# The selector and region products of the first attention layer, issued as 32x128 tiles in place of pairs of 32x64 tiles

## The edit

The two tiles of 32x64 that stand beside each other in the array's columns, with the same moving operand, become one tile of 32x128. `scores` and `bounds` then issue 8 instead of 16 of these matmuls for each image. The moving operand, the columns written, the banks and the order of accumulation stay. The semaphores are raised by the same number of instructions (four, one for each row group).

```diff
                 for o in range(CT):
-                    for e in range(2):
-                        for r in range(QUADS):
-                            at = r * 512 + o * TOKENS
-                            last = nc.tensor.matmul(G[e * WTOK:(e + 1) * WTOK, at:at + TOKENS], pick[own_rows(r), 2 * o + e, :],
-                                                    ct[own_rows(r), :], start=False, stop=True,
-                                                    tile_position=(r * COL, e * WTOK), skip_group_check=True)
-                            if o == CT - 1 and e == 1:
-                                last.then_inc(s_ready, 1)
+                    for r in range(QUADS):
+                        at = r * 512 + o * TOKENS
+                        last = nc.tensor.matmul(G[:, at:at + TOKENS],
+                                                pick[own_rows(r), 2 * o:2 * o + 2, :].rearrange("p e k -> p (e k)"),
+                                                ct[own_rows(r), :], start=False, stop=True,
+                                                tile_position=(r * COL, 0), skip_group_check=True)
+                        if o == CT - 1:
+                            last.then_inc(s_ready, 1)
...
                 for t in range(TT):
-                    for ww in range(2):
-                        for r in range(QUADS):
-                            at = r * 512 + t * TOKENS
-                            last = nc.tensor.matmul(G[ww * WTOK:(ww + 1) * WTOK, at:at + TOKENS],
-                                                    region_queries[own_rows(r), win(2 * t + ww)], region_keys[own_rows(r), :, :],
-                                                    start=False, stop=True, tile_position=(r * COL, ww * WTOK),
-                                                    skip_group_check=True)
-                            if t == TT - 1 and ww == 1:
-                                last.then_inc(max_ready, 1)
+                    for r in range(QUADS):
+                        at = r * 512 + t * TOKENS
+                        last = nc.tensor.matmul(G[:, at:at + TOKENS], region_queries[own_rows(r), t * P:(t + 1) * P],
+                                                region_keys[own_rows(r), :, :], start=False, stop=True,
+                                                tile_position=(r * COL, 0), skip_group_check=True)
+                        if t == TT - 1:
+                            last.then_inc(max_ready, 1)
```

## The program it belongs to

```python
qn = q / max(norm(q), 1e-12);  kn = k / max(norm(k), 1e-12)
logits = einsum('bhnd,bhmd->bhnm', qn, kn) * exp(min(logit_scale, log(100)))
logits = logits + 16 * sigmoid(bias)               # a bias for each head and relative position
logits = where(mask, -inf, logits)                 # windows that wrap around the image edge
o = einsum('bhnm,bhmd->bhnd', softmax(logits), v)
x = x + roll(o @ Wo.T + bo)
x = x + L1_conv(group_norm(x))                     # second layer: masked attention over 512 tokens
```

## Where the time went without the edit

| | before |
|---|---|
| median of 3 runs | 1199.47 us |
| the profiled execution's own time | 1193.8 us |
| its span | 1192.1 us, mean granted clock 0.983 |
| TensorE busy | 1144.6 us (96%), 21406 matmul records |
| weight loads busy | 836.2 us (70%) |
| VectorE / ScalarE / GpSimd busy | 947.2 (79%) / 638.6 (54%) / 208.6 us (18%) |
| chain that ended last, by engine | PE 86%, DVE 7%, issue 4% |
| of it line 387 / 411 | 4% / 3% |

### Profiler output for the unedited kernel

One profiled execution on the slowest core, in us unless ns is written; L12 is line 12 of the kernel. 1 busy time (PEld: TensorE's weight loads), 2 busy tenths in 40 slices (PEclk: granted clock), 3 DMA queues, 4 the chain that ended last, 5 costly groups with the idle time before them and its releaser, 6 DMA issues.

```text
span 1192.1 us, 50874 instructions
## 1 busy us (share of the span) xinstructions
PE 1144.6 (96%) x21406; PEld 836.2 (70%) x21406; DVE 947.2 (79%) x1704; ACT 638.6 (54%) x1051; POOL 208.6 (18%) x271
## 2 busy tenths in 40 slices
PE   6999999999999999998999999999999999999994
PEld 2777777777777777776667777777777777777762
DVE  4588888888888888876697878778787878787863
ACT  3365566666666665553555555555555555555550
POOL 1001111111111111011222222221222212122220
PEclk9799999999999999999999999999999999999997
DMA  2100000000000000000122222222313222222223
GB/s 86 57 17 21 22 18 18 18 18 18 18 18 18 18 18 4 4 4 1 29 47 64 46 62 50 57 59 48 65 44 69 41 66 44 64 45 62 45 67 77
DMA packets 180189, 46.04 MB, mean 39 GB/s; under 512 B 146308, under 2 KB 179350, under 8 KB 180118
## 3 DMA queue, kind: packets, MB, share of 16 engines
q1 hardware_dynamic: 175840, 43.62, 15.6%
q10 hardware_dynamic: 4280, 1.40, 0.5%
HBM read 27.56 MB, written 17.30 MB: 38 GB/s over the span
## 4 chain that ended last, share of the span: by engine, by line
PE 86%; DVE 7%; issue 4%; DMA 1%; ACT 1%; SPq 1%; ACTq 0%; DVEq 0%
PE psG L1109 14%; PE psA L491 10%; PE psA L1151 7%; PE psG L1131 6%; PE psE L1209 5%; PE psA L1170 5%; PE psA L430 5%; PE psE L444 5%; PE psA L1184 4%; PE psG L387 4%; PE psG L411 3%; DVE stack L1436 3%; PE psA L455 3%; PE psE L465 3%; DVE stack L1431 3%
## 5 line engine op out<-in xcount | busy, mean ns | idle before, releaser
L1405 DVE TENSOR_REDUCE cm<-psG 128x4 f32<-128x1024 f32 (+1 forms) x192 | 235.0, 1224 | 116.8 <-PE psG L1131 116.8
L1267 ACT ACTIVATE probs<-psG 128x1024 f32<-128x1024 f32 x192 | 196.2, 1023 | 128.2 <-PE psG L1109 127.8
L1109 PE MATMUL psG<-stack 32*128 32x256 f32 (+1 forms) x2048 | 218.3, 341 | 7.1 <-DVE cm L1405 6.5
L1484 POOL TENSOR_SCALAR_AFFINE_SELECT probs<-probs 128x1024 f32<-128x1024 f32 x128 | 139.2, 1099 | 471.8 <-ACT probs L1267 471.7
L1118 PE MATMUL psG<-stack 32*128 32x256 f32 (+1 forms) x2048 | 219.6, 341 | 0.4 <-issue 0.4
L1109 PEld LDWEIGHTS psG<-stack 32*128 32x128 f32 x2048 | 149.8, 185 | 64.2 <-DVE cm L1405 27.6
L1118 PEld LDWEIGHTS psG<-stack 32*128 32x128 f32 x2048 | 149.6, 185 | 2.8 <-issue 2.1
L892 POOL TENSOR_TENSOR X<-X,probs 128x96 f32 (+5 forms) x128 | 64.1, 529 | 482.9 <-ACT probs L622 482.9
L491 PE MATMUL psA<-probs,xh 128*128 128x512 f32 x256 | 129.8, 633 | 2.4 <-ACT xh L655 1.7
L1170 PE MATMUL psA<-xh,wqk 128*128 128x256 f32 x512 | 121.0, 380 | 0.0
L1431 DVE RECIPROCAL stack<-stack 128x128 f32<-128x128 f32 x128 | 115.7, 929 | 4.5 <-DMA stack<-totals 4.5
(11 more groups left out here) (146 smaller groups left out, 1893.6 us busy)
## 6 DMA issues: line engine op xcount, KB each, us to landing
X<-in_xr SPq DMA_DIRECT2D x32, 256.0 KB, 2.7
stack<-scratch_heads SPq DMA_DIRECT2D x32, 256.0 KB
stack<-totals SPq DMA_DIRECT2D x64, 128.0 KB
out<-X SPq DMA_DIRECT2D x32, 256.0 KB, 3.1
scratch_heads<-stack SPq DMA_DIRECT2D x126, 64.0 KB
totals<-stack SPq DMA_DIRECT2D x126, 4.0 KB
probs<-in_wqk ACTq DMA_DIRECT2D x1, 512.0 KB, 4.6
wqk<-in_wqk SPq DMA_DIRECT2D x1, 512.0 KB, 3.8
```

The source lines that it names most:

```text
L1109: last = nc.tensor.matmul(G[:, to:to + b.size], km[i.k][own_rows(r), o, e, b.keys_of(o) * P:(b.keys_of(o) + 1) * P], qm[i.k][own_rows(r), ...
L1267: nc.scalar.activation(weights[i.k][:, b.weights_at:b.weights_at + 1024], G[:, base:base + 1024], ACT.Exp).then_inc(exp_done, 1)
L1405: nc.vector.reduce_max(slots, scores, AX_X).then_inc(max_done, 1)
L1484: nc.gpsimd.affine_select(out=diagonal, in_=diagonal, compare_op=ALU.is_ge, fill=0.0, base=0, pattern=[[0, QUADS], [0, 2], [sign, P]], cha ...
```

## A guess before measuring

TensorE's own queue was taken to bound the kernel; no time from the removed matmuls, plus 5.5 us for 64 new tile-shape changes (6 us, at most 13, fewer instructions perhaps returning some), gave 1205 us, range 1195 to 1215 us.

## Measured

New time over old: 1.0388, so slower.

The changed kernel takes 1242.24 us (median of 10 runs, 1239.65 to 1246.70), the kernel before on the same chip 1194.22 us (10 runs). The ratio, taken over the runs and not from the two medians, is 1.0388, with a 95% interval of [1.0351, 1.0425]: slower by 3.9%. The profiled execution took 1245.85 us, with a span of 1243.7 us, 51.6 us more than before, at a mean granted clock of 0.970 instead of 0.983.

What follows compares the result with a forecast made beforehand.

Steps and rivals of the forecast that it cites:

- That four wide tiles go together, so that eight take as long as sixteen narrow ones: In the changed layer-one stages: four bfloat16 32x128 tiles take 0.11 us together, eight 0.22 us, as long as the sixteen now.
- The reading of layer two: Layer two's float32 32x128 tiles, four row groups, two records each, were read as going every 0.22 us, 0.11 us a pass.
- That the change of tile form costs 0.10 us a stage, 6 us in all, at most 13: In two stages of 32 images, 64 new changes from 32x64 to 32x128: 0.10 us each, 6 us; at most 0.20, 13 us.
- That fewer instructions could at most give something back: At TensorE's issue of the sixteen matmuls, about 0.014 us each: fewer instructions may give back some of the tile-change cost.
- The second 0.10 us: In layer two, the last step before the next tile change also takes 0.32 instead of 0.22 us: 0.20 for both sides.
- That what a stage of TensorE gains or loses, the kernel gains or loses: From 60 to 540 us TensorE is busy for 470.89 of 480 us, so its stage gains or losses are the kernel's.
- The rival that named 41 us: In 64 changed stages, wide tiles run one at a time: 64 x 0.64 = 41 us added; no own chance, over 2% slower 0.06.

## Afterwards

### Why the prediction was wrong

The main cause: the change shortened and moved the code of TensorE's loop over the images of layer one, so that its instructions no longer stayed loaded. Ten iterations that repeat the loop's code needed no load before and now load 45 blocks of 16 KB. TensorE stands idle in each reload for two pauses of 1.9 to 2.6 us and some shorter ones, and each of the ten pauses begins within 0.5 us of the start of a load. The ten iterations grew from 298.6 to 350.2 us, and these 51.6 us are the whole difference of the spans. With 144 instructions added ahead of the loop, and the wide tiles kept, the kernel took 1197.17 us (ratio 1.0037); with 112 added to the kernel before, without any wide tile, it took 1292.24 us (ratio 1.0834).

How the 51.6 us divide, from the iterations: the wide stages cost 10 x 0.44 = 4.4 us. Five iterations with a reload took 195.7 us instead of 5 x 30.3 = 151.5, 44.2 us more. The five between them took 154.5 us, 3.0 us more, but these are times from branch to branch. Counted from the first record of `scores` to the same one in the next iteration, the five between took 151.9 us, so that nearly all of the loss lies in the five with a reload. Of the 44.2 us, the waits are the larger part: the one long iteration whose granted clock stayed at 1.00 took 36.6 us, 6.3 above 30.3. Five times that is 31.5 us. The remaining 12.7 us go with the clock, which in the other four was at half for part of the time. Their idle time was no longer: 5.8 us in the longest (42.5 us, mean clock 0.84) and 5.3 us in one of 38.9 us (0.91), against 5.7 us at full clock. What grew was TensorE's busy time, 36.66 and 33.58 us against 30.96 us. The division supposes that the five reloads are alike, and no run was made for it alone.

**That four wide tiles go together, so that eight take as long as sixteen narrow ones.** Right in its outcome. Eight take 0.33 us in the chain, of which 0.22 us is two waves; one at a time would be about 0.86 us. With the wide tiles in `scores` alone, an iteration costs 0.2 us more and not the 1.3 us of two stages at 0.64. The reading of layer two behind it was off by a factor of two, though. These are two lines of the kernel before, start, length and what, for one step of the 32x128 matmuls there:

```profile
803.64 0.38 PE L1109 MATMUL psG<-stack 32*128 32x256 f32 x2
803.66 0.38 PE L1118 MATMUL psG<-stack 32*128 32x256 f32 x2
```

A step of 0.22 us holds four records, and a float32 matmul leaves two, so that four float32 tiles take two steps and not one. A bfloat16 wave of four in 0.11 us does not follow from that. As far as the forecast rested on this reading, that it came true was luck.

**That the change of tile form costs 0.10 us a stage, 6 us in all, at most 13.** Right at its lower end. With 144 instructions added ahead of the changed kernel's loop, so that nothing was reloaded, the change cost 0.11 us a stage, 4.4 us for the forty stages of the ten iterations. The whole kernel took 1197.17 us against 1192.53 us, 4.6 us more, with an interval of about 2 to 7 us. The second 0.10 us that the rows of layer two showed did not appear.

**That fewer instructions could at most give something back.** This is the step that failed. It took the number of instructions for a matter of issue rate, 0.014 us each, and left the position of the code out of the sum. Nothing came back that the iterations show: with 64 instructions fewer in the loop and no reload, an iteration took 30.3 us instead of 29.9. What the removal did instead was to move the loop's start from instruction 3862 to 3714 and its end from 5577 to 5365 (counted in instructions from TensorE's first), and that cost the other 47 us. The sum and the range of 1195 to 1215 us had no term for it.

**That what a stage of TensorE gains or loses, the kernel gains or loses.** Right for layer one, where nothing but TensorE's queue set the pace: VectorE was busy for 268.6 of the 350.2 us, nothing absorbed the pauses, and the ten iterations' 51.6 us are the kernel's.

**The rival that named 41 us.** It came near the measured loss with the wrong cause. It had tiles of this shape run one at a time, 0.64 us more for a stage; the stages lost 0.11. A number that fits is no evidence for a mechanism: the mechanism says where the time must be lost, and the trace shows another place.

The Trainium skill, page "Runtime: NRT & Kernel Launch", section "Instruction fetch mechanics", says that instructions are fetched in blocks of 16 KiB, that TensorE holds 128 KiB, 2048 instructions, as a FIFO, and that a taken branch whose target is outside the current window forces a fetch before work goes on. The traces agree on the blocks (16384 bytes a packet, on average one for each 257 instructions ahead of the loop's end in the kernel before). They agree on the stall, which in the chain of the changed kernel begins 4.4 us behind the branch at 256.18 us. Loops of up to 1715 instructions, nearly seven blocks, ran ten times without a load, which fits the 2048. The same section speaks of two cache lines and a two-page window; there the traces differ, by these same loops.

What stays open is the exact rule. The loop stood at seven positions in all, two with reloads and five without, and they fit this: it reloads when it starts ahead of an instruction x, between 3718 and 3778, and ends behind an instruction y, between 5321 and 5365, or the same with both moved by 256. As a mechanism this reads: passing y makes the sequencer fetch the next block, and this drops the oldest one, which still holds the loop's start. A load 0.6 to 0.7 us ahead of the branch, at the start of each reload, fits that. With 176 instructions added ahead of the loop, the kernel before was expected from the rule to run without a reload, and did, in 1195.79 us. But the dropping itself is inferred. Nor was it tested why the changed kernel reloads in every second iteration and the kernel before, moved by 112, in each, nor why a load is waited for at some places of the loop and not at others.

### What to carry to other kernels

When a loop holds as many instructions of one engine as here, 1651 to 1715, the profile's line on instruction packets belongs in every comparison. More packets with fewer instructions, and idle time that ends with "issue" a few microseconds behind the loop's branch, were here the sign that the code's position had changed and not the work. Time such an edit at more than one position (some dozens of harmless instructions ahead of the loop, here 1242 to 1197 us) before judging the edit itself. A merge of small tiles that already run side by side saved instructions only, and paid for each new change of tile form, here 0.11 us.

### What the runs showed of the hardware

- The position of TensorE's loop alone made 96 us of difference: the kernel before took 1292.2 us with 112 instructions added ahead of it and 1195.8 us with 176.
- In the changed kernel, eight of the ten pauses of 1.9 to 2.6 us for instructions ended close to a fall of the granted clock to 0.5 (1.2 instead of 2.4 GHz) for 3.4 to 6.8 us, as behind 260.59 and 281.08 us. The clock fell between 0.4 us before and 1.7 us after the end of the pause. With 112 instructions ahead of the kernel before it was seven of twenty such pauses, and three of its ten iterations kept the full clock. So a pause of this length does not bring the fall each time.
- The step from 32x64 tiles to 32x128 tiles cost 0.11 us. In the timeline of the changed kernel the first weights of the new form start to be loaded only when the first matmul starts, at 271.35 us, with "issue" named as what the load unit waited for:

```profile
271.35 0.12 PEld L417 LDWEIGHTS psG<-region_keys,region_queries 32*128 32x128 bf16 x8 [0.17 <-issue]
271.35 0.40 PE L417 MATMUL psG<-region_keys,region_queries 32*128 32x256 bf16 x8
```
